# A mixture-of-experts stage: TensorE's and VectorE's programs written out tile by tile instead of looped

**Profile.** How to read it: one execution, slowest core, us unless ns; L and a number is a source line. 1 busy time by engine, 2 the same in 40 slices (tenths; PEclk the granted TensorE clock), 3 DMA queues, 4 the chain that set the end, 5 groups by cost and what they waited for, 6 DMA issues and landing times. The chain is left out here.

```text
span 1589.4 us, 29816 instructions
## 1 busy us (share of the span) xinstructions
PE 1454.9 (92%) x7546; PEld 1027.1 (65%) x7547; DVE 962.5 (61%) x1427; ACT 738.5 (46%) x1418; POOL 867.6 (55%) x708
## 2 busy tenths in 40 slices
PE   6999999699999999988659999999999999999990
PEld 5878888444444444433548787777777777877870
DVE  2334344777878888898735555555555555555554
ACT  4212221278787788775143444444344543444233
POOL 4425333545666766745465646646566666576221
PEclk9999999899999999998669999999999999999995
DMA  6201013464576558532265546656666666473336
GB/s 213 66 21 50 13 42 56 80 97 69 92 136 128 94 113 154 95 55 69 70 219 129 151 111 155 155 124 160 133 154 153 155 170 146 117 186 75 60 57 224
DMA packets 94869, 180.64 MB, mean 114 GB/s; under 512 B 19240, under 2 KB 22056, under 8 KB 94152
## 3 DMA queue, kind: packets, MB, share of 16 engines
q1 hardware_dynamic: 75096, 133.04, 33.5%
q0 software_dynamic: 18544, 46.13, 15.6%
q10 hardware_dynamic: 1152, 0.52, 0.2%
HBM read 116.32 MB, written 33.73 MB: 94 GB/s over the span
## 5 line engine op out<-in xcount | busy, mean ns | idle before, releaser
L943 DVE TENSOR_REDUCE stage<-ps_a 128x2 f32<-128x1024 f32 x256 | 300.0, 1217 | 69.8 <-PE ps_a L1293 69.2
L2072 POOL TENSOR_TENSOR we_split<-we_raw,we_split 128x512 f32 (+1 forms) x192 | 248.5, 1535 | 103.2 <-ACT we_split L2063 103.2
L741 ACT ACTIVATE probs<-ps_b 128x512 f32<-128x512 f32 x504 | 274.2, 596 | 52.6 <-PE ps_b L1308 47.6
L2377 PE MATMUL ps_y<-we_split,hT 128*128 x912 | 233.3, 404 | 6.6 <-DVE hT L2308 3.4
L2377 PE MATMUL ps_g<-we_split,xT 128*128 x912 | 230.8, 402 | 8.4 <-issue 6.7
L2377 PE MATMUL ps_u<-we_split,xT 128*128 x912 | 231.2, 402 | 0.0
L2377 PEld LDWEIGHTS ps_g<-we_split,xT 128*128 128x128 f32 x912 | 170.6, 189 | 60.5 <-issue 21.7
L2377 PEld LDWEIGHTS ps_y<-we_split,hT 128*128 128x128 f32 x912 | 166.9, 189 | 45.0 <-issue 10.0
L2377 PEld LDWEIGHTS ps_u<-we_split,xT 128*128 128x128 f32 x912 | 166.3, 189 | 34.5
L2177 POOL DMA_INDIRECT scratch_acc<-x_keep,to_rows x76 | 121.2, 1595 | 92.9 <-issue 55.2
L2167 POOL DMA_INDIRECT x_rows<-scratch_x,from_rows x79 | 78.6, 994 | 130.8 <-ACT from_rows L2236 105.3
(11 more groups left out here) (346 smaller groups left out, 2251.0 us busy)
## 6 DMA issues: line engine op xcount, KB each, us to landing
we_raw<-in_w_expert SPq DMA_DIRECT2D x192, 256.0 KB
stack<-xT_raw SPq DMA_DIRECT2D x192, 128.0 KB, 5.4
we_bias<-in_b_expert SPq DMA_DIRECT2D x16, 768.0 KB, 4.2
stage<-in_w SPq DMA_DIRECT2D x5, 1024.0 KB, 4.8
xT_raw<-in_xT SPq DMA_DIRECT2D x4, 1024.0 KB, 6.4
x_tok<-in_x POOLq DMA_DIRECT2D x16, 256.0 KB, 3.1
acc_sb<-scratch_acc SPq DMA_DIRECT2D x8, 512.0 KB, 8.0
out<-res_sb SPq DMA_DIRECT2D x8, 512.0 KB, 4.6
```

The costliest lines, as they stand in the source:

```text
L741: nc.scalar.activation(probs[:, n % 3, h], src[:], ACT.Exp, scale=DH ** -0.5).then_inc(b_kept, 1)
L943: nc.vector.tensor_reduce(out[:, :, i, k % NC], ps_a[i][:], AX.X, ALU.max, negate=True).then_inc(a_kept[i], 1)
L2072: nc.gpsimd.tensor_tensor(lo, W["raw"][:, k, c], hi, ALU.subtract).then_inc(W["lo"], 1)
L2377: mm = nc.tensor.matmul(out[:], left[:, a, c], w[:, bass.ds(par, 1), k, b, c].squeeze(1), start=(n == 0), stop=(n == len(passes) - 1))
```

**Timings so far.**

- median of three runs: 1588.98 us (1588.62 to 1595.35)
- the profiled execution, its span: 1591.02 us, 1589.4 us
- TensorE busy over the span: 1454.9 us (92%)
- VectorE, ScalarE, GpSimd busy: 962.5 (61%), 738.5 (46%), 867.6 us (55%)
- first gate product of the stage, last down product (start): 816.90 us, 1548.90 us
- granted TensorE clock from 830 to 1545 us, share of full speed: 1.00

**Computes.**

```python
logits = x @ router_weight.T + router_bias
top_val, top_idx = jax.lax.top_k(logits, TOP_K)
...
gate_up = jnp.einsum('th,ehd->etd', x, gate_up_proj) + gate_up_proj_bias[:, None, :]
gate = jnp.minimum(gate_up[..., ::2], LIMIT)
up = jnp.clip(gate_up[..., 1::2], -LIMIT, LIMIT)
glu = gate * jax.nn.sigmoid(gate * ALPHA)
out = jnp.einsum('etd,edh->eth', (up + 1.0) * glu, down_proj) + down_proj_bias[:, None, :]
out = out * router_scores.T[:, :, None]
out = out.sum(axis=0)
```

**Change tried.** TensorE and VectorE get all 76 rounds written out, with the round's number known when the program is built. ScalarE and GpSimd get the loop as it was. In the written-out rounds the number of the round is a constant, so the values that are waited for and the columns of the tables are constants too; the expert and the slot of its weights are still read from the tables.

```diff
-        def loop(engine, body, end):
-
-
+        def rolled(engine, body):
             for j in range(U):
                 body(j, j)
             with engine.Fori(1, TILES // U) as r:
                 for j in range(U):
                     body(U * r + j, j)
+
+        def in_line(engine, body):
+            for i in range(ROUNDS):
+                body(i, i % U)
+
+        def rounds(engine, run, body, end):
+
+
+            run(engine, body)
             more = engine.value_load(G["active"][:, ROUNDS:ROUNDS + 1], min_val=0, max_val=1)
...
-            loop(pool, body, end)
+            rounds(pool, rolled, body, end)
...
-            loop(act, body, end)
+            rounds(act, rolled, body, end)
...
-            loop(dve, body, end)
+            rounds(dve, in_line, body, end)
...
-            loop(pe, body, end)
+            rounds(pe, in_line, body, end)
```

**Predicted.** The prediction took TensorE to bound the experts' stage, with 21.7 us of disturbance between tiles 4 and 75; removing about 11 us of it, at iteration starts, gives 1578 us, with 1568 to 1590 as the range.

**Outcome.** About level: a run takes 0.37% less time than it did.

The kernel after takes 1584.60 us (median of 20 runs, 1582.17 to 1590.37). Beside it on the same chips the kernel before took 1591.01 us (median of 20 runs). The ratio is 0.9963, with a 95% interval of 0.9954 to 0.9973: about 5.9 us faster (0.0037 x 1591), with 4.3 to 7.3 us inside the interval. The forecast was 11 us. The profiled execution's span is 1584.5 us (1589.4 before).

What follows compares the result with a forecast made beforehand.

Steps and rivals of the forecast that it cites:

- my three outcomes: Whole kernel: faster by over 0.5% has a chance of 0.58, within 0.5% 0.29, slower by over 0.5% 0.13.
- tiles without a pause are bound by TensorE and do not change: Experts' stage from the fifth tile on: TensorE sets the pace; an undisturbed tile takes 9.27 us.
- fetching keeps up in straight code: TensorE's written-out program: straight fetching seems to keep up, as attention's 1,024 value matmuls show 0.0 us of idle time.
- fetching that falls behind and a time of 1605 us: TensorE while weights load: a pause every second tile, 38 us in place of 21.7; slower by over 0.5% had chance 0.13.
- VectorE's half is worth nothing measurable: VectorE in the experts' stage: it is no limit and gains nothing that counts from the change.
- The pauses have no partner engine, so I read them as TensorE's own program: Pauses at iteration starts: blamed on TensorE's branch back, fetching behind it and wait values computed in registers; about 11 us.
- the whole 11 us at iteration starts: First tiles of an iteration carry about 11 us of the 21.7 us disturbance, expected to go nearly wholly.
- the two pauses ahead of tile 20: Before the down product and the gate product, both put down to "issue": tile 20 began 1.48 us too late.
- the other three positions: Tiles of an iteration other than its first: 3 to 4 us of disturbance each, little of it expected to go.

**Why the prediction was right in direction and wrong in size.**

I forecast 1578 us, 11 us less than before, with 1568 to 1590 as the range. The kernel took 1584.60 us, a ratio of 0.9963: inside the range, faster, but by only 5.9 us, 0.37%, so that of my three outcomes the one I thought likeliest (faster by over 0.5%, 0.58) did not come and the second (within 0.5%, 0.29) did.

**The main cause.** TensorE ran into gathers that GpSimd issues too late, and so kept only about half of what writing out its program had gained. Without the return to the loop's start and the register arithmetic, TensorE's sequencer, which reads the program and hands matmuls to the array, has less to do between products: the pauses before gate products fell from 12.3 to 3.0 us over tiles 4 to 75. About half of that was given back: the pauses before down products rose from 9.4 to 13.9 us. Of these, 12.5 us stand in 27 rounds in which the sequencer went on within 0.1 us of the landing of a later tile's rows, and GpSimd issues that gather only behind its cutting of the next expert's weights. At tile 8 the array was 0.96 us ahead of the kernel before; the gather behind it was issued only 0.23 us earlier, and so the down product that waited for it began only 0.25 us earlier. With GpSimd's cutting spread over three tiles instead of two, the pauses of the in-line program came to 3.9 us instead of 16.9, and the kernel took 1570.38 us.

**Right: tiles without a pause are bound by TensorE and do not change.** 9.27 us before, 9.28 after.

**Right: fetching keeps up in straight code.** Queue 8, which brings TensorE's instructions, moved 38 packets in the stage instead of 2, and after GpSimd's spreading such a program still ran with 3.9 us of pauses in 662. What I had feared, fetching that falls behind and a time of 1605 us, did not happen.

**Right: VectorE's half is worth nothing measurable.** With TensorE alone in line the kernel took 1585.97 us.

**Wrong, the step that failed: "The pauses have no partner engine, so I read them as TensorE's own program".** From it I took the whole 11 us at iteration starts for the gain. Of the two pauses ahead of tile 20 one was TensorE's own: 0.80 us before the gate product went to 0.10. The other, 0.68 us before the down product, was a wait of the sequencer for a late gather, and it was still 0.55 after the change. A pause is named after what the array waited for; here the sequencer had been held some 2 us earlier while the array was still fed, so the row said "issue". The order of the program could have warned me: this down product stands ahead of the branch back, so the return cannot have held it. Of the 11.0 us at iteration starts 7.5 stood before the gate product, and these fell to 1.2; 3.5 stood before the down product, and these became 3.7. In the other three positions, which I had left unchanged, the pauses before gate products fell too, from 4.8 to 1.9 us, but those before down products rose from 5.9 to 10.2. I had also looked only at the row of the gate products: that of the down products named another engine, VectorE's cut of h, for 3.4 of its 6.6 us of idle time.

**Also missed: that a loop's cost depends on the lead.** At tile 12 the loop cost nothing before the change, at tile 20 0.80 us, with the same instructions. The sequencer reaches the loads of a down product about 3.3 us ahead of it in quiet rounds, and the return shows only where a late gather from GpSimd or a late cut of h on ScalarE has used this up. With GpSimd's cutting spread the looping kernel still took 1579.54 us, 9.2 us more than the in-line one; 6.2 of these lie between tiles 4 and 75, and the rest is not explained. There ScalarE's 5.5 us of cutting still delayed the h of each expert's first tile: of 7.5 us of pauses before gate products 6.3 stand right behind the 14 rounds in which the sequencer waited over 1.4 us for it (0.4 in a quiet round). That they go when ScalarE's cutting is spread is not shown, for the two runs that spread it, in line and looping, were spoilt by a slower loop of ScalarE.

**What to carry to other kernels.**

A pause that a profile puts down to "issue" on an engine that is otherwise full is not yet that engine's own cost: ask for the sequencer's instructions ahead of it, and see whether it was held by a wait while the array was still fed. Before removing work from the engine that sets the pace, look for what the engine will meet next; here the gain ran into a gather that stood behind other work on GpSimd, and spreading that work over three tiles was worth another 13 us (ratio 0.9880 after 0.9963, of 1590 us). An in-order engine should have the transfer that another engine needs ahead of its bulk work, or bulk work in portions that end before the transfer is due.

**What the runs showed of the hardware that was not expected.**

A return to the start of a loop on TensorE took 218 ns where the body was four rounds, with two packets of instructions in the whole stage, and 3934 ns where it was 36 rounds. On ScalarE the time from the branch to the next instruction was 0.3 us, and 3.9 us at the first return of a body with three branches in each tile instead of one; over 16 returns it was 2.5 to 4.0 us. On GpSimd it rose from 0.3 to between 2.8 and 4.1 us when the body had three branches in each tile instead of two. The packets of queue 14 rose with it. These are its lines from 860 to 1530 us: after the change, with GpSimd's cutting spread, and with ScalarE's spread too.

```profile
q14 instruction: 12, 0.10, 0.1%
...
q14 instruction: 101, 0.83, 0.4%
...
q14 instruction: 178, 1.46, 0.8%
```

So a short loop seems to stay loaded, and a longer one seems to be fetched again at each return; at which length was not measured.

Loading one table entry into a register of TensorE's sequencer took 0.30 us as a rule, and up to 0.93 us in this line. Two such loads stand ahead of each gate product and two ahead of each down product.
